# An entrance that loads angles and noises first, with feed-forward products ahead of attention

## The diff under test

- Angles and noises lie side by side in one input of 16 chunks of 1 MB, each a quarter of the rows and half of the columns of one matrix. SyncE's queue loads them ahead of the attention weights; VectorE adds (`A`), ScalarE takes the sine or cosine.
- As each chunk is done, TensorE does its part of the feed-forward products of segments 0 to 2 (`ch`), six PSUM banks open at a time; `mc` adds their squares into one of ten tiles `rr`.
- Then `FIRST` brings the attention weights, with feed-forward products of segment 3 between them (`f`). Feed-forward units of segments 3 to 14 are spread over the steps, three to a middle step instead of four; `ma` adds squares in place.
- Only the first four segments' xn is transposed on TensorE; all other transposes are the DMA's.
- From segment 2 on the reciprocal root of the variance is three Newton steps on GpSimd instead of a logarithm and an exponential on ScalarE.
- The first segment's projections go through the rows of the weights in order, the second half behind a wait of its own.

```diff
-TP = 3
-TA = 3
 NXT = 5
+NFT = 10
+NANG = 4
+AHEAD = 3
 NAT = 3
...
...
-FULL = """d0 mg1- d1 x1- d2 ps0 ps1 es0 d3 k0 st0 k1 k2 k3 st1 es1 lnsc q0 fin1- elk z1 q1 q2 q3 lnsh c0 c1 a0 mu a1 af0 t0 c2 c3
-    af1 w0 z0 mg0 w1 ps2 ps3 es2 v0 v1 n elq v2 v3 t1 es3 w2 vg w3 z2 g0 z3 g1 av0 g2 g3 e0 x0 fin0 e1 ldr ldx e2 e3 av1"""
-FINAL = """d0 ps0 ps1 es0 d1 d2 d3 c0 mg1- z0 es1 z1 c1 c2 c3 g0 g1 ps2 ps3 es2 g2 g3 c0' fin1- es3 c1' x1- c2' z2 c3' w0 a0 a1
-    w1 mg0 e0 av0 e1 e2 e3 z3 fin0 mg1 w2 w3 d0' d1' d2' d3' x0 ldr av1 e0' e1' e2' e3' x1 fin1 mg0' w0' w1' g0'
-    g1' g2' fin0' g3' mh0' mh1' w2' w3' fh0' fh1'"""
+FIRST = """G f0 f1 f2 f3 W0 st0 st1 ln W1 f0 f1 f2 f3 q0 q1 q2 q3 af0 af1 W2 f0 f1 f2 f3 W3 t0 t1 k0 k1 k2 k3 elq W4 f0 f1 f2 f3
+    elk W5 n v0 v1 v2 v3 GS vg"""
+SECOND = """ldr f0 f1 f2 ps0 ps1 es0 f3 k0 k1 es1 k2 k3 elk z0 z1 q0 q1 q2 q3 f0 a0 mu a1 f1 f2 f3
+    ps2 ps3 es2 es3 z2 v0 n elq v1 v2 v3 z3 vg f0 f1 av0 f2 x0 f3 av1 ldx"""
+THIRD = """ldr x1- ps0 ps1 es0 k0 st0 k1 es1 k2 k3 st1 ln elk z0 z1 q0 q1 q2 q3 f0 a0 mu a1 f1 f2 f3 af0 t0
+    ps2 ps3 es2 w0 w1 es3 af1 z2 v0 n t1 elq v1 v2 v3 z3 w2 vg w3 f0 f1 mg0 av0 f2 x0 f3 av1 fin0 ldx"""
+FULL = """f0 mg1- f1 x1- f2 ps0 ps1 es0 f3 k0 st0 k1 es1 k2 k3 st1 ln fin1- elk z0 z1 q0 q1 q2 q3 f0 a0 mu a1 f1 f2 f3 af0 t0
+    ps2 ps3 es2 w0 w1 es3 af1 z2 v0 n t1 elq v1 v2 v3 z3 w2 vg w3 f0 f1 mg0 av0 f2 x0 f3 av1 fin0 ldr ldx"""
+FINAL = """c0' c1' x1- c2' ps0 ps1 es0 es1 c3' mg1- d0' d1' z0 z1 d2' d3' a0 a1 fin1- ldr w0 w1 ps2 ps3 es2 es3 ma1 w2 w3 z2 z3 e0' ma0' e1'
+    e2' e3' mg0 g0' fin0 av0 x0 mg1 av1 x1 g1' fin1 mg0' w0' w1' g2' g3' fin0' mh0' mh1' w2' w3' fh0' fh1'"""
 
 
 def make_plan():
-    behind = {"c": 1, "d": 1, "e": 1, "g": 1, "w": 1, "mg": 1, "fin": 1, "mh": 1, "fh": 1,
+    behind = {"c": 1, "d": 1, "e": 1, "g": 1, "w": 1, "ma": 1, "mg": 1, "fin": 1, "mh": 1, "fh": 1,
               "q": -1, "k": -1, "v": -1, "elq": -1, "elk": -1, "n": -1, "vg": -1,
-              "st": -2, "lnsc": -2, "lnsh": -2, "af": -2, "t": -2, "ldx": -4, "ldr": 0}
+              "st": -4, "ln": -4, "af": -4, "t": -4, "ldx": -6, "ldr": 0}
     shift = {"=": 2, "-": 1, "'": -1}
-    once = ("Z", "W", "F", "L", "R", "G", "GS")
+
+    def norm(s):
+        return [("st", s, 0), ("st", s, 1), ("ln", s, 0)]
+
+    def turn(s):
+        return [("t", s, 0), ("t", s, 1)]
+
+    def chase(phase, chunk, *units):
+        part = []
+        for k in units:
+            part.append(("ch", phase, 4 * k + chunk))
+            if phase > 1 and chunk == 3:
+                part.append(("mc", phase, k))
+        return part
+
     plan = [("Z", -1, 10)]
     for u in range(2):
-        plan += [("st", 0, u), ("lnsc", 0, u)]
-    for u in range(2):
-        plan += [("lnsh", 0, u), ("af", 0, u)]
-    plan += [("t", 0, 0), ("t", 0, 1), ("ldx", 2, 0)]
-    steps = [(-1, ENTER), (0, FIRST), (1, SECOND), (2, THIRD), (3, FOURTH)]
-    steps += [(i, FULL) for i in range(4, LAST)] + [(LAST, FINAL)]
+        plan += [("st", 0, u), ("ln", 0, u), ("nm", 0, u), ("af", 0, u)]
+    plan += [("st", 1, 0), ("st", 1, 1), ("ln", 1, 0)] + turn(0) + [("A", -1, 0), ("nm", 1, 0)] + chase(0, 0, 0, 1)
+    plan += [("af", 1, 0), ("af", 1, 1), ("A", -1, 1)] + turn(1)
+    plan += chase(0, 0, 2, 3) + chase(0, 1, 0, 1, 2, 3) + norm(2) + [("A", -1, 2), ("af", 2, 0), ("af", 2, 1)]
+    plan += chase(0, 2, 0, 1, 2, 3) + turn(2) + [("A", -1, 3)]
+    for chunk in range(3):
+        plan += chase(0, chunk, 4, 5)
+    for c in range(3, 15):
+        phase, chunk = c // 4, c % 4
+        if chunk == 3:
+            plan += chase(phase, 3, 0, 1, 2, 3) + [("A", -1, c + 1)] + chase(phase, 3, 4, 5)
+        else:
+            plan += chase(phase, chunk, 0, 1, 2, 3, 4, 5) + [("A", -1, c + 1)]
+        plan += {9: [("st", 3, 0)], 10: [("st", 3, 1), ("ln", 3, 0)], 11: [("af", 3, 0)], 12: [("af", 3, 1)]}.get(c, [])
+        if c == 13:
+            plan += turn(3)
+    plan += chase(3, 3, 0, 1, 2, 3, 4, 5)
+    units = [(op, s) for s in range(AHEAD, LAST) for op in ("c", "d", "e", "g")]
+    unit = -1
+    steps = [(-1, FIRST), (0, SECOND), (1, THIRD)]
+    steps += [(i, FULL) for i in range(2, LAST)] + [(LAST, FINAL)]
     for i, order in steps:
         for name in order.split():
             late = shift.get(name[-1], 0)
             name = name.rstrip("=-'")
             op = name.rstrip("0123456789")
             n = int(name[len(op):] or 0)
-            seg = -1 if op in once else i - behind.get(op, 0) - late
-            if op == "s":
-                plan += [("ps", seg, n), ("es", seg, n)]
-            elif op in once or 0 <= seg < NSEG:
+            seg = -1 if op in ("W", "G", "GS") else i - behind.get(op, 0) - late
+            if i == -1 and op in ("st", "ln", "af", "t"):
+                seg += 1
+            if op == "f":
+                unit += n == 0
+                plan.append((*units[unit], n))
+                before = units[unit - 1] if unit > 0 else ("", 0)
+                if n == 1 and before[0] in ("d", "g"):
+                    plan.append(("ma", before[1], int(before[0] == "g")))
+            elif op in ("W", "G", "GS") or 0 <= seg < NSEG:
                 plan.append((op, seg, n))
     return plan
 
 
 PLAN = make_plan()
...
+PLACED = {("t", s, n): f"B{b + n}" for s, b in ((0, 6), (1, 4), (2, 6), (3, 0)) for n in range(2)}
+PLACED.update({("ch", p, k): f"B{(2 * AHEAD * p + k) % 8}" for p in range(4) for k in range(2 * AHEAD)})
+BANKS = {"D0": (0, 1), "D1": (2, 3), "M0": (4, 5), "M1": (6, 7), **{f"B{b}": (b,) for b in range(8)}}
...
-    th_d = nc.dram_tensor("th", [D, D], F32, kind="ExternalInput").ap()
-    thn_d = nc.dram_tensor("thn", [D, D], F32, kind="ExternalInput").ap()
-    ph_d = nc.dram_tensor("ph", [D, D], F32, kind="ExternalInput").ap()
-    phn_d = nc.dram_tensor("phn", [D, D], F32, kind="ExternalInput").ap()
+    ang_d = nc.dram_tensor("angles", [2 * D, 2 * D], F32, kind="ExternalInput").ap()
...
-    rr = [[sbt(f"rr{i}{u}", [128, 1024], BF16)[:, :] for u in range(2)] for i in range(2)]
-    ii = [ffv[:, 2048 + 1024 * u:3072 + 1024 * u] for u in range(2)]
-    ss = sbt("ss", [128, 1024], BF16)
+    rr = [sbt(f"rr{i}", [128, 1024], BF16)[:, :] for i in range(NFT)]
+    ii = [sbt(f"ii{i}", [128, 1024], BF16)[:, :] for i in range(2)]
...
+    stage = (xr_sb[0][:, :], xr_sb[1][:, :], PT[:, :].bitcast(F32), Pn[:, :].bitcast(F32))
...
+                if s == 0:
+                    if n == 2:
+                        e.wait_ge(w_cast[of + 1], 1)
+                    for kt in (2 * n, 2 * n + 1):
+                        for mt in range(4):
+                            t = e.matmul(pd[:, 256 * mt:256 * mt + 256],
+                                         w_b[:, 512 * kt + 128 * mt:512 * kt + 128 * mt + 128],
+                                         xnT[0][:, 256 * kt:256 * kt + 256], start=(kt == 0 and mt % 2 == 0),
+                                         stop=(kt == NKT - 1), skip_group_check=True)
+                else:
+                    for kt in range(NKT):
+                        t = e.matmul(pd[:, 256 * n:256 * n + 256], w_b[:, 512 * kt + 128 * n:512 * kt + 128 * n + 128],
+                                     xnT[s % NXT][:, 256 * kt:256 * kt + 256], start=(kt == 0), stop=(kt == NKT - 1))
...
+            elif op == "ch":
+                k, chunk = n // 4, n % 4
+                own, u, half = k // 2, k % 2, s % 2
+                w_b = cos_b if s < 2 else sin_b
+                if chunk == 0:
+                    if s == 0:
+                        e.wait_ge(*xnT_ready(own, u))
+                    for used in used_before(("ch", s, k)):
+                        e.wait_ge(*used)
+                if k == 0:
+                    e.wait_ge(sine_done, 4 * s + chunk + 1)
+                for kt in (2 * chunk, 2 * chunk + 1):
+                    t = e.matmul(bank_of[SLOT["ch", s, k]], xnT[own][:, 256 * kt + 128 * u:256 * kt + 128 * u + 128],
+                                 w_b[:, 1024 * kt + 512 * half:1024 * kt + 512 * half + 512],
+                                 start=(kt == 0), stop=(kt == NKT - 1))
+                if chunk == 3:
+                    t.then_inc(ch_mm, 1)
...
+            elif op == "A":
+                src = stage[n % NANG]
+                e.wait_ge(d_ang[n % NANG], 16 * (n // NANG + 1))
+                e.tensor_tensor(src[:, 0:1024], src[:, 0:1024], src[:, 1024:2048], ALU.add).then_inc(sum_done, 1)
...
+            elif op == "ma":
+                tile = ff_tile(s, n)
+                e.wait_ge(rr_done[n], s - AHEAD + 1)
+                e.wait_ge(ii_done[n], s - AHEAD + 1)
+                e.tensor_tensor(tile, tile, ii[n], ALU.add).then_inc(ss_done, 1)
+            elif op == "mc":
+                part = ff_tile(n // 2, n % 2)[:, 512 * (s % 2):512 * (s % 2) + 512]
+                e.wait_ge(ch_done, 2 * AHEAD * s + n + 1)
+                e.tensor_tensor(part, part, ii_half(2 * AHEAD * (s - 2) + n), ALU.add).then_inc(sc_done, 1)
...
```

(174 more changed lines are left out.)

400 lines of the change are left out of this document (143 added, 257 removed).

## The computation

```python
xn = layernorm(x)                                   # x: (8, 4096, 1024)
# attention over 16 segments of 256 rows, 8 heads of 64
q, k, v = xn @ Wq, xn @ Wk, xn @ Wv                 # each 1024 -> 512
for each segment:
    att_mem = (elu(q) + 1) @ mem / ((elu(q) + 1) @ z)
    mem, z  = mem + (elu(k) + 1).T @ v, z + sum(elu(k) + 1)
    att_dot = softmax(q @ k.T / 8) @ v
    att     = gate * att_mem + (1 - gate) * att_dot # gate = sigmoid(betas)
attn = att @ Wo                                     # 512 -> 1024
# feed-forward
real = xn @ cos(theta + theta_noise)                # 1024 -> 1024
imag = xn @ sin(phi + phi_noise)
y = x + attn + sqrt(real**2 + imag**2)
```

## Baseline

| what | before |
|---|---|
| median of 3 runs | 574.46 us (574.05 to 575.72) |
| the profiled execution: its time, its span | 576.41 us, 574.6 us |
| TensorE busy | 534.0 us (93%), 4081 instructions |
| VectorE busy | 379.2 us (66%) |
| ScalarE busy | 357.2 us (62%) |
| GpSimd busy | 20.4 us (4%) |
| DMA moved | 101.72 MB, mean 177 GB/s |

### Profiler output for the unedited kernel

How to read it: one execution, slowest core, us unless ns; L and a number is a source line. 1 busy time by engine, 2 the same in 40 slices (tenths; PEclk the granted TensorE clock), 3 DMA queues, 4 the chain that set the end, 5 groups by cost and what they waited for, 6 DMA issues and landing times.

```text
span 574.6 us, 11654 instructions; the slowest of 8 cores (567.5 to 574.6 us)
## 1 busy us (share of the span) xinstructions
PE 534.0 (93%) x4081; PEld 300.6 (52%) x4081; DVE 379.2 (66%) x624; ACT 357.2 (62%) x534; POOL 20.4 (4%) x32
## 2 busy tenths in 40 slices
PE   5647976999999999999999999999999999999996
PEld 2325652655644646455464646464645556464442
DVE  3265674659575686767676777867776767656555
ACT  2535777596866755746475757566574747475754
POOL 2012130100000000000000000000000000000000
PEclk9785996999999999999999999999999999999999
DMA  8999999964119766785848586778768584853444
GB/s 217 310 324 226 275 264 208 242 209 112 38 77 272 203 120 211 124 242 91 237 108 191 166 157 212 114 235 118 214 125 238 96 200 69 202 120 90 141 101 184
DMA packets 129034, 101.72 MB, mean 177 GB/s; under 512 B 108881, under 2 KB 108881, under 8 KB 128978
## 3 DMA queue, kind: packets, MB, share of 16 engines
q1 hardware_dynamic: 124098, 83.15, 57.3%
q0 software_dynamic: 4880, 17.83, 13.4%
HBM read 58.76 MB, written 16.78 MB: 131 GB/s over the span
## 4 chain that ended last, share of the span: by engine, by line
PE 84%; ACT 7%; issue 3%; DMA 2%; DVE 2%; SPq 0%; ACTq 0%; DVEq 0%
PE pd L520 39%; PE pd L393 19%; PE pd L502 8%; PE pd L407 8%; PE pm L432 3%; PE pm L481 2%; DMA xr_sb<-wq 2%; ACT Pn L728 2%; PE pm L452 1%; DVE nm L603 1%; PE pm L465 1%; PE pm L441 1%; ACT lns L760 1%; ACT sin_b L740 1%; ACT cos_b L740 0%
## 5 line engine op out<-in xcount | busy, mean ns | idle before, releaser
L520 PE MATMUL pd<-sin_b,xnT 128*128 128x512 bf16 x512 | 120.1, 379 | 1.3 <-ACT rr L744 0.8
L520 PE MATMUL pd<-cos_b,xnT 128*128 128x512 bf16 x512 | 118.6, 379 | 0.0
L728 ACT ACTIVATE Pn<-pm,nm 128x256 bf16<-128x256 f32 x256 | 100.4, 482 | 17.8 <-DVE nm L603 17.1
L603 DVE TENSOR_REDUCE nm<-pm 128x4 f32<-128x1024 f32 x64 | 77.9, 1218 | 30.8 <-PE pm L432 30.8
L520 PEld LDWEIGHTS pd<-cos_b,xnT 128*128 128x128 bf16 x512 | 48.5, 98 | 54.2 <-issue 0.6
L520 PEld LDWEIGHTS pd<-sin_b,xnT 128*128 128x128 bf16 x512 | 46.2, 97 | 57.6 <-issue 9.2
L744 ACT ACTIVATE rr<-pd 128x1024 bf16<-128x1024 f32 x32 | 32.8, 1024 | 62.1 <-PE pd L520 62.1
L393 PE MATMUL pd<-xnT,wq_b 128*128 128x256 bf16 x512 | 63.9, 285 | 5.8 <-ACT wq_b L683 4.7
L760 ACT ACTIVATE lns<-ss,cb 128x1024 f32<-128x1024 bf16 x31 | 35.6, 1149 | 45.7 <-DVE ss L651 45.7
L407 PE MATMUL pd<-wv_b,xnT 128*128 128x512 bf16 x256 | 61.3, 390 | 0.0
L502 PE MATMUL pd<-wo_b,aT 128*128 128x512 bf16 x256 | 60.5, 379 | 0.0
(11 more groups left out here) (104 smaller groups left out, 512.3 us busy)
## 6 DMA issues: line engine op xcount, KB each, us to landing
x_sb<-x SPq DMA_DIRECT2D x32, 512.0 KB, 8.1
xr_sb<-x SPq DMA_DIRECT2D x16, 1024.0 KB, 6.7
y<-xr_sb SPq DMA_DIRECT2D x31, 512.0 KB, 3.0
xr_sb<-wq SPq DMA_DIRECT2D x2, 1024.0 KB, 12.1
cos_b<-wk SPq DMA_DIRECT2D x2, 1024.0 KB, 18.2
sin_b<-wv SPq DMA_DIRECT2D x2, 1024.0 KB, 19.5
stg<-th POOLq DMA_DIRECT2D x2, 1024.0 KB, 11.4
stg<-thn POOLq DMA_DIRECT2D x2, 1024.0 KB, 11.4
```

Source lines behind the costliest of these rows:

```text
L520: t = e.matmul(pd[:, 512 * half:512 * half + 512], xnT[s % NXT][:, 256 * kt + 128 * u:256 * kt + 128 * u + 128], w_b[:, 1024 * kt + 512 * ...
L603: e.reduce_max(nm[:, 4 * n:4 * n + 4], Mp[SLOT["ps", s, n]][:, :].rearrange("p (g c) -> p g c", c=256), axis=AX.X, negate=True).then_inc(m ...
L728: t = e.activation(Pn[u][:, 256 * h:256 * h + 256], pm[:, 256 * g:256 * g + 256], AF.Exp, bias=nm[:, 4 * n + g:4 * n + g + 1])
```

## Forecast, written ahead of the run

TensorE was taken to bound the kernel: chase to 76 us, 452 us of remaining TensorE work and 8 us idle at the end gave 536 us; 8 us for new stalls made 544 us, range 531 to 562 us.

## On the chip

Run time went up by 2.5%.

| | before | after |
|---|---|---|
| time | 575.2 us median of 6 runs (574.1 to 576.4) | 589.1 and 590.1 us in two runs of 6 |
| ratio | 1 | 1.0247, 95% interval 1.0218 to 1.0275 |

Their median is 583.2 us; most rows are of core 6, which took 581.3 us, and 570.0 us before.

A forecast was written before the change was run, and what follows sets the result against it.

The forecast's parts named there:

- That TensorE bounds the middle of the kernel: From 144 to 500 us TensorE is busy 355.5 of 356 us; a middle step drops from about 31 to 27.5 us.
- The sum of the work: TensorE's lasting work: 534.0 us less fillers and transposes is 510 us, taken as 502 us; 452 us remain behind the chase.
- The 8 us that I took off for the low clock: In TensorE's lasting work, 8 us estimated off for products run at a low clock early on: 510 to 502 us.
- The end of the chase, 76 us,: Entrance: 21 MB at 308 GB/s take 68 us; with first transfer's start and last chunk's work the chase ends near 76 us.
- hide under the loads: Entrance: products chasing the angles, 45 us, hide under loads of 16.8 MB of angles and noises and 4.2 MB of x.
- The idle time at the end, 8 us,: After 500 us TensorE had been idle 7 us before the change; 8 us were kept for the end.
- The new stalls, 8 us in all,: An allowance of 8 us for new stalls, added to 536 us.
- The strongest way to a slower end: Attention's chain holds each of 13 steps at 30.5 us, first steps and end lose 5 us: near 580 us; slower: 0.08.

The follow-up runs named there:

- a second kernel: Against the changed kernel: the entrance's changed order (A3's sum and W2's cast ahead of waits for GpSimd) plus the longer last step; 586.9 to 590.6 us, ratio 1.0238.

## Afterwards

### Why the prediction was wrong

Forecast was 544 us (531 to 562), faster with a chance of 0.89; measured are 589 to 590 us, against 575.2 us before. The main cause of the slower kernel that an experiment shows is the new entrance's order: the loads of the angles are held by work that stands ahead of them in VectorE's and ScalarE's queues, so that the chase (the feed-forward products that follow the angles as they load) ends at 88 us (median). With the same instructions reordered so that no load waited, the chase ended at 80.6 us and the kernel took 578.0 to 582.9 us, ratio 1.0062 instead of 1.0247: 10.6 of the 14.2 us. About 7 us of that lie in the chase; some 3 us lie behind it, where the reordered kernel also casts a part of the key weights ahead of a wait for GpSimd (TensorE's wait for it fell from 3.5 to 1.3 us).

The second loss is larger, 17 us, and is read from the trace: the middle steps and the end, from which feed-forward products were taken, became shorter by 17 us less than those products were worth. The one run that tried to win some of it back, with two units more in the last step and two fewer in the steps ahead of it, took 593.0 to 601.2 us and won nothing, so this part is argued and not shown by an experiment. A unit is 16 feed-forward products, 3.45 us.

Point by point:

- **That TensorE bounds the middle of the kernel** was right before the change (355.5 us busy of 356 us), and was carried on to shorter steps, where it holds no longer. A middle step fell from 31.1 to 28.1 us, with three or four at 29 us, for one unit of 3.45 us less; over ten steps 26.9 us came back of 34.5 us. Core 6 waited 3.3 us there for transposed probabilities, 2.2 us once for a DMA transpose of xn, and in nearly every step for the release of a PSUM bank (mostly 0.2 us apiece), where it had waited 0.7 us in all. With a further unit taken out of a step TensorE waited 2.4 to 2.6 us in it on every core, mostly for VectorE to free the banks of the scores: the step became 1.1 us shorter where the granted clock stayed at 1.00 (two cores of eight, in a second kernel five of eight), and 0.3 to 0.6 us longer where it was 0.94.
- **The sum of the work** was 10.5 us too low. 452 us were to remain behind the chase; core 6 had 462.5 us. The 8 us that I took off for the low clock were an estimate that did not come true: the low clock came back with the new waits (32 products of the keys took 5.3 us behind a wait of 3.5 us, 3.8 us behind one of 1.3 us).
- **The end of the chase, 76 us,** failed. The rate of loading in it was right or low: 308 GB/s assumed, 293 to 342 GB/s per window of core 6 with the loads unheld. What failed is that the products "hide under the loads": I let the loads run without a stop. Four staging buffers are refilled only when a sum on VectorE and a cosine on ScalarE are done, and both stood in order behind segment 2's normalization (5.4 us of waiting for GpSimd), its transposes, and squares that wait for TensorE. The DMA's share fell to 0.48 from 30 to 40 us. With the loads unheld the chase ended at 80.6 us, still 4.6 us above the forecast.
- **The idle time at the end, 8 us,** was 13 (behind 500 us core 6 was busy 68.1 of 81.3 us): the stretch behind the last memory update kept 9.3 us more than its fewer units allow. With four units instead of eight beside the last segment's attention, TensorE waited 4.3 us for one DMA transpose of probabilities, and the products behind it ran at a low clock (0.57 from 565 to 572 us on core 6; 1.00 from 540 to 560 us). With two units more there the wait was 1.5 us on one core and 2.9 us on another and this stretch gained 4 us, but the whole kernel gained nothing.
- **The new stalls, 8 us in all,** were 21 us on core 6. Behind the chase TensorE stood idle 34.0 us (496.5 us, 462.5 us busy), 13 us of it at the end, against 16 us allowed for stalls and end together: 18 us more. The sum of these errors closes on that core: 8.8 us (chase) + 10.5 us (work) + 18.0 us (idle) = 37.3 us = 581.3 - 544. The slowest core is some 8 us above that one; I had taken the rows of the slowest core and no spread.
- **The strongest way to a slower end** named the right mechanism, steps no longer bound by TensorE, at the wrong size: 30.5 us a step was said, 28.1 to 29.3 us came. It did not name the held loads, nor a later end of the chase at all.
- The gain that was there is 10.2 us, between the first memory update and that of segment 4, where TensorE's transposes (8.2 us of the probabilities alone) and waits for exponentials went.

Even with the loads unheld the kernel is 0.6% slower than before: its entrance then gains 5 us and the second stretch 10 us, and the middle and the end keep 17 us. Open stays how much of that a better order of the middle steps would win back, which wasn't tried. With the root of segments 2 to 4 on ScalarE the kernel took 596.3 to 601.6 us, and the first memory update came at 138.5 us (median) against 132.9 us, with four more table loads of 1.28 us each on ScalarE ahead of it; whether these are the whole difference wasn't settled.

### What to carry to other kernels

When transfers are to run ahead through a few staging buffers, follow every operation that frees a buffer back through its engine's queue: anything ahead of it that waits, on whatever engine, stops the transfers; moving one wait can just bring out the next one, as here. Work taken out of a step shortens it only down to what the other engines allow, so ask what else a step waits for as soon as the bounding engine has less to do, and keep enough independent products for the last step, where nothing follows. A removed unit is priced by the step that remains, not by its own duration.

### What the runs showed that was not expected

- A chain of 16 dependent operations on 128x2 elements took GpSimd 6.1 us (26.8 to 32.9 us), one every 0.34 us, though most show only 0.19 us busy. The wait for it was 5.4 to 5.7 us at VectorE.
- All eight cores loading at once each had 293 to 345 GB/s from 20 to 70 us at a DMA share of 0.96 to 1.03 in the run with the loads unheld, in chunks with rows of 8 KB; in the kernel before, with two input streams added in the DMA by GpSimd's queue, the windows from 50 to 80 us had a share of 1.02 to 1.06 and 256 to 297 GB/s.
- Two waits of TensorE, of 3.3 and 3.5 us, were followed by slower products (16 in 3.57 us instead of 1.91 us, at a granted clock of 0.50; 32 in 5.3 us instead of 3.8 us), so that such a wait cost about half as much again as its own length.
- In one step of two kernels all cores had the same waits on TensorE (2.4 to 2.6 us), yet the step took 27.0 us on seven of the sixteen, with a granted clock of 1.00, and 28.4 to 28.7 us on nine, with 0.94: equal waits, and only some of them were followed by the lower clock.
